# A first graph layer formed during the load of adj, with adj as the moving operand

### What does this kernel compute?

```python
# layer 0
adj = adj_matrix + jnp.eye(n); deg = jnp.sum(adj, axis=1); dinv = deg ** (-0.5)
x = node_feats @ W.T + b
x = (x - mean) / (std + 1e-06)          # over the rows, ddof=1
return (dinv[:, None] * adj * dinv[None, :]) @ x
# layer 1: softmax over the neighbours of adj * scores, then weights @ inputs
# layer 2: weights = where(dist < 1, exp(-(1/r - 1)^2 / 0.5), 0), which is 0 for values 0 and 1
# layer 3: relu(adj @ x @ gcn_w + gcn_b), layer norm, mamba block
```

### What does the change do?

The load and layer 0 become one block, `front`. The weights are standardised instead of the linear result, and for each group of four row tiles of adj the degrees, dinv and z are made during the load. A product of layer 0 is now a block of z as weights (three parts) and 512 columns of the transposed adj moving, so that it comes out transposed and is turned back at the end. From piece 26 on up to two such entries (three matmuls each) follow the transposes of a piece. VectorE evicts three of four pieces and ScalarE one, from two banks instead of four; ScalarE sums the bits of every piece. The degrees come from these sums. The proof that adj is binary is completed by a column of ones in layer 1's product, and one flag before layer 3 stands in place of the two.

```diff
-        slots = [z1f[:, i * PW:(i + 1) * PW] for i in range(6)] + [z2f[:, N + i * PW:N + (i + 1) * PW] for i in range(2)]
+        slots = [z2f[:, i * PW:(i + 1) * PW] for i in range(6)]
...
+        ENTRY_FROM = 26
+        DEG_AT, MUL_AT, HI_AT, RES_AT, MID_AT, LO_AT = 18, 20, 21, 22, 23, 24
+
+        def evicts_on_act(p):
+
+            return p % 4 == 1
...
+        early = [(g, k, jb) for g in range(NC - 1) for k in range(min(g, NC - 3) + 1)
+                 for jb in (range(4 * g + 4) if k == g else range(4 * g, 4 * g + 4))]
+        in_load = []
+        queue = list(early)
+        for p in range(NPIECES):
+            quota = 2 if p % 3 else 1
+            now = [e for e in queue[:quota] if p >= 16 * e[0] + ENTRY_FROM]
+            queue = queue[len(now):]
+            in_load.append(now)
+        after = queue + [(NC - 2, NC - 2, jb) for jb in range(4 * (NC - 1))]
+        after += [(NC - 1, k, jb) for k in range(NC - 1) for jb in range(T - 4, T)]
+        after += [(NC - 1, NC - 1, jb) for jb in range(T)]
...
+                def acc(k):
+                    return bank[2 + k if k < NC - 2 else k - (NC - 2)]
+
...
+                            sp.wait_ge(q_rdy, old + 1)
+                            sp.wait_ge(bits_sum, old + 1)
...
+                    def raw_linear(g):
+
+                        pe.wait_ge(xT_act if g % 2 == 0 else xT_dve, g // 2 + 1)
+                        if g == 0:
+                            pe.wait_ge(w_ev, 1)
+                        if g >= 2:
+                            pe.wait_ge(raw_read, g - 1)
+                        nc.tensor.matmul(bank[5 + g % 2][:, :], w0T[:, :], xT0[:, g * CH:(g + 1) * CH],
+                                         start=True, stop=True).then_inc(raw_ps, 1)
+
...
+                    def linear(g):
+
+                        if g == 0:
+                            pe.wait_ge(ws_ev, 2)
+                            pe.wait_ge(xT_act, NC // 2)
+                            pe.wait_ge(xT_dve, NC // 2)
+                        if g >= 2:
+                            pe.wait_ge(lin_act if g % 2 == 0 else lin_dve, g // 2)
+                        b = bank[3 + g % 2]
+                        nc.tensor.matmul(b[:, :], ones_f[0:1, :], brow.unsqueeze(1).broadcast_to([1, 4, P]),
+                                         start=True, stop=False)
+                        for q in range(4):
+                            last = nc.tensor.matmul(b[:, q * P:(q + 1) * P], xT0[:, (4 * g + q) * P:(4 * g + q + 1) * P],
+                                                    w0sT, start=False, stop=(q == 3))
+                        last.then_inc(lin_ps, 1)
+
+                    ready = [-1]
...
+                    def entry(g, k, jb):
+
+                        if g > ready[0]:
+                            ready[0] = g
+                            pe.wait_ge(f_z, g + 1)
+                            pe.wait_ge(at_act, evicts_act(16 * g + 15))
+                            pe.wait_ge(at_dve, evicts_dve(16 * g + 15))
+                        for part in range(3):
+                            z = z1[:, jb, part * D:(part + 1) * D]
+                            if jb // 4 == k:
+                                q = jb - 4 * k
+                                nc.tensor.matmul(acc(k)[:, :], z, at8[:, 4 * k:4 * k + 4, jb, :],
+                                                 start=(jb == 0 and part == 0), stop=False)
+                                last = nc.tensor.matmul(acc(k)[:, q * P:(q + 1) * P], z, ident_bf[:, :],
+                                                        start=False, stop=(jb == T - 1 and part == 2))
+                            else:
+                                last = nc.tensor.matmul(acc(k)[:, :], z, at8[:, 4 * k:4 * k + 4, jb, :],
+                                                        start=(jb == 0 and part == 0), stop=(jb == T - 1 and part == 2))
+                        if jb == T - 1:
+                            last.then_inc(f_mm, 1)
+
+                    def back(k):
+
+                        pe.wait_ge(f_ev, k + 1)
+                        for q in range(4):
+                            last = nc.tensor.transpose(acc(k)[:, q * P:(q + 1) * P], ytmp[k % 2][:, q * P:(q + 1) * P],
+                                                       ident[:, :])
+                        last.then_inc(f_bk, 1)
+
+                    pe.wait_ge(s_first, 16 * 3)
+                    pe.wait_ge(s_const, 2)
+                    nc.tensor.transpose(bank[7][:, 0:P], w0r, ident[:, :]).then_inc(w_tp, 1)
+                    for p in range(NPIECES):
+                        pe.wait_ge(q_rdy, p + 1)
+                        if p >= 2:
+                            if evicts_on_act(p - 2):
+                                pe.wait_ge(at_act, evicts_act(p - 2))
+                            else:
+                                pe.wait_ge(at_dve, evicts_dve(p - 2))
+                        for b in range(BLK):
+                            last = nc.tensor.transpose(bank[p % 2][:, :].bitcast(BF16)[:, b * P:(b + 1) * P],
+                                                       q01[:, p % 2, b * P:(b + 1) * P], ident_bf[:, :])
+                        last.then_inc(q_tp, 1)
+                        if p < NC:
+                            x_turned(p)
+                        if 1 <= p < 1 + NC:
+                            raw_linear(p - 1)
+                        if p == WS_AT:
+                            scaled_weights()
+                        if WS_AT + 1 <= p < WS_AT + 1 + NC:
+                            linear(p - WS_AT - 1)
+                        for e in in_load[p]:
+                            entry(*e)
+                    pe.wait_ge(at_act, evicts_act(NPIECES - 1))
+                    pe.wait_ge(at_dve, evicts_dve(NPIECES - 1))
+                    for e in after:
+                        entry(*e)
+                        g, k, jb = e
+                        if g == NC - 1 and jb == T - 1 and 1 <= k < NC - 1:
+                            back(k - 1)
+                        if k == NC - 1 and jb == 3:
+                            back(NC - 2)
+                    back(NC - 1)
...
+                    act.wait_ge(miss0, 1)
+                    for p in range(NPIECES):
+                        if p < NC and p % 2 == 0:
+                            act.wait_ge(p_tp, p + 1)
+                            nc.scalar.copy(xT0[:, p * CH:(p + 1) * CH], bank[3][:, :]).then_inc(xT_act, 1)
+                        a = slots[p % len(slots)]
+                        act.wait_ge(q_rdy, p + 1)
+                        nc.scalar.activation(a, a.bitcast(U32), ACT.Copy, scale=2.0 ** -23,
+                                             accum_out=miss[:, p:p + 1]).then_inc(bits_sum, 1)
+                        if evicts_on_act(p):
+                            act.wait_ge(q_tp, p + 1)
+                            if p // 16 in (5, 6):
+                                act.wait_ge(lin_ps, NC)
+                            if p // 16 == 7:
+                                act.wait_ge(f_z, 6)
+                            nc.scalar.copy(big[:, p * PW:(p + 1) * PW], bank[p % 2][:, :].bitcast(BF16), saturate=False)\
+                                .then_inc(at_act, 1)
+                        if WS_AT + 2 <= p < WS_AT + 2 + NC:
+                            lin_in(p - WS_AT - 2)
+                        for g in range(NC - 1):
+                            if p == 16 * g + HI_AT:
...
+                    def degrees(g):
+                        four = slice(4 * g, 4 * g + 4)
+                        dve.wait_ge(bits_sum, 16 * g + 16)
+                        seq(nc.vector.tensor_reduce(den[:, four], miss[:, 16 * g:16 * g + 16]
+                                                    .rearrange("p (r k) -> p r k", k=NP), AX_X, ALU.add))
+                        seq(nc.vector.tensor_scalar(deg[:, four], den[:, four], 1.0 / ONE_BITS, 2.0 ** 23, ALU.mult, ALU.add))
+                        nc.vector.tensor_scalar(deg[:, four], deg[:, four], 1.0 - 2.0 ** 23, None, ALU.add)\
+                            .then_inc(f_deg, 1)
+
+                    def z_mul(g):
+                        dve.wait_ge(f_dinv, g + 1)
+                        dve.wait_ge(lin_act if g % 2 == 0 else lin_dve, g // 2 + 1)
+                        nc.vector.tensor_tensor(v4(lin_at[g]), v4(lin_at[g]), bc(dinv[:, 4 * g:4 * g + 4], 4), ALU.mult)\
+                            .then_inc(f_res, 1)
+
+                    def z_res(g):
+                        dve.wait_ge(f_hi, 2 * g + 1)
+                        nc.vector.tensor_tensor(v4(lin_at[g]), v4(lin_at[g]), z1[:, 4 * g:4 * g + 4, 0:D], ALU.subtract)\
+                            .then_inc(f_res, 1)
+
+                    def z_lo(g):
+                        dve.wait_ge(f_hi, 2 * g + 2)
+                        nc.vector.tensor_tensor(z1[:, 4 * g:4 * g + 4, 2 * D:3 * D], v4(lin_at[g]),
```

(209 more changed lines are left out.)

396 lines of the change are left out of this document (122 added, 274 removed).

### Where does the old version spend its time?

One profiled execution on the slowest core, in us unless ns is written; L12 is line 12 of the kernel. 1 busy time (PEld: TensorE's weight loads), 2 busy tenths in 40 slices (PEclk: granted clock), 3 DMA queues, 4 the chain that ended last, 5 costly groups with the idle time before them and its releaser, 6 DMA issues.

```text
span 1282.9 us, 16979 instructions
## 1 busy us (share of the span) xinstructions
PE 1069.8 (83%) x5955; PEld 593.9 (46%) x5955; DVE 896.9 (70%) x1771; ACT 560.1 (44%) x1068; POOL 552.3 (43%) x517
## 2 busy tenths in 40 slices
PE   5567666699999499999898998989899897969674
PEld 3466666466666255555343433434344343323231
DVE  4888888553434568787702688597886969898984
ACT  5788888410000210000015474565665656767541
POOL 0000000200000000101001799989797988999993
PEclk9755665599999799999999899999899998888887
DMA  9789989000000000000001243334343333343431
GB/s 306 275 292 321 321 313 334 29 1 1 1 1 1 2 1 1 1 1 1 17 1 43 91 138 110 132 108 139 100 131 103 127 128 122 135 132 133 148 130 37
DMA packets 64396, 141.37 MB, mean 110 GB/s; under 512 B 8744, under 2 KB 13616, under 8 KB 64304
## 3 DMA queue, kind: packets, MB, share of 16 engines
q1 hardware_dynamic: 64304, 140.22, 32.3%
HBM read 137.57 MB, written 2.62 MB: 109 GB/s over the span
## 4 chain that ended last, share of the span: by engine, by line
PE 22%; issue 9%; DVE 9%; POOL 8%; ACT 2%; DVEq 0%; POOLq 0%; ACTq 0%
PE bank L1427 9%; PE bank L589 6%; POOL z L1581 3%; PE bank L1397 3%; DVE bank L1628 2%; POOL z L1589 2%; POOL big L1581 1%; DVE z L1635 1%; DVE bn L1594 1%; POOL big L1589 1%; PE bank L1412 1%; DVE bank L1642 1%; PE bank L1391 1%; PE bank L1403 1%; DVE big L1635 1%
## 5 line engine op out<-in xcount | busy, mean ns | idle before, releaser
L1581 POOL TENSOR_TENSOR z<-big 128x512 f32<-128x512 f32 x184 | 228.7, 1269 | 17.1 <-PE bank L1427 16.6
L1427 PE MATMUL bank<-z,ident 128*128 128x512 f32 x368 | 194.3, 663 | 44.8 <-DVE z L1635 39.2
L589 PE MATMUL bank<-big,z 128*128 128x512 fp8e4 x768 | 184.1, 387 | 6.6 <-PEq L597 3.9
L611 PE MATMUL bank<-z,big 128*128 128x387 bf16 x1024 | 171.7, 330 | 17.0 <-DVE z L663 17.0
L1539 ACT ACTIVATE bank<-big,alog 128x512 f32<-128x512 f32 x256 | 166.3, 684 | 37.6 <-DVE big L1617 24.1
L484 PE MATMUL bank<-z,big 128*128 128x384 bf16 x1024 | 173.6, 328 | 3.3 <-DVE z L538 3.3
L348 PE MATMUL bank<-ident_bf,q_mem 128*128 128x128 bf16 x1024 | 118.5, 288 | 65.4 <-DVE q_mem L398 65.3
L367 ACT CAST big<-bank 128x1024 fp8e4<-128x1024 bf16 x128 | 126.6, 1023 | 50.2 <-PE bank L348 50.0
L1628 DVE TENSOR_TENSOR_SCAN bank<-bank,state,z 128x512 f32<-128x512 f32 x94 | 116.4, 1279 | 38.7 <-ACT bank L1539 16.7
L611 PEld LDWEIGHTS bank<-z,big 128*128 128x128 fp8e4 x1024 | 99.8, 98 | 88.8 <-DVE z L663 17.4
L1427 PEld LDWEIGHTS bank<-z,ident 128*128 128x128 f32 x368 | 74.8, 210 | 137.7 <-DVE z L1635 64.7
(11 more groups left out here) (176 smaller groups left out, 1333.8 us busy)
## 6 DMA issues: line engine op xcount, KB each, us to landing
z<-in_adj_dram SPq DMA_DIRECT2D x128, 512.0 KB, 5.9
big<-bc_rows SPq DMA_DIRECT2D x256, 256.0 KB, 3.5
out_dram<-q_mem SPq DMA_DIRECT2D x8, 256.0 KB, 2.4
z<-in_L_gnn_conv_w_dram SPq DMA_DIRECT2D x1, 512.0 KB, 3.6
bc_rows<-big SPq DMA_DIRECT2D x8, 64.0 KB, 2.4
win<-in_L_gnn_w_in_dram SPq DMA_DIRECT2D x1, 256.0 KB
wout<-in_L_gnn_w_out_dram SPq DMA_DIRECT2D x1, 128.0 KB
w0T<-in_L_gnn_W_dram SPq DMA_DIRECT2D x1, 64.0 KB, 1.8
```

The lines of the kernel that those rows point to most:

```text
L589: last = nc.tensor.matmul(l3_bank(k)[:, :], z1[:, jb, part * D:(part + 1) * D], at8[:, 4 * k:4 * k + 4, jb, :], start=(i == 0), stop=(i == ...
L611: last = nc.tensor.matmul(bank[r % 8][:, 0:ZW - 1], at8[:, r, jb, :], z2[:, jb, 0:ZW - 1], start=(jb == 0), stop=(jb == T - 1))
L1427: nc.tensor.matmul(Y[h][:, :], ident[:, :], w_pairs[pair(t)][h], start=first_of_chunk(t), stop=last_of_chunk(t)).then_inc(m["summed"], 1)
L1581: nc.gpsimd.tensor_tensor(w_pairs[pair(t)][h], own(c)["dtu"][h], bs[t % BUFS], ALU.mult)\
```

### How fast was the old version?

| What | Value |
|---|---|
| time before, median of 3 | 1284.45 us (1284.28 to 1286.99) |
| the profiled execution | 1284.67 us, span 1282.9 us |
| last piece made binary, by VectorE | 231.62 us |
| first and last product of layer 0 | 247.29 and 423.15 us |
| first product of layer 1 | 440.11 us |
| TensorE busy in 25:120, 120:240, 240:410, 480:600 | 61.67, 77.62, 165.56, 120.00 us |
| VectorE busy in the same | 77.95, 96.58, 73.50, 96.40 us |
| ScalarE busy in the same | 77.70, 96.98, 9.89, 0.00 us |
| granted TensorE clock in the same | 0.66, 0.57, 0.97, 1.00 |
| share of the DMA engines in the same | 0.85, 0.82, 0.00, 0.00 |

### Did it help?

Change in run time: -4.3%.

The changed kernel takes 1229.87 us (median of 4, 1222.60 to 1236.17) against 1284.37 us before: ratio 0.957, interval 0.9499 to 0.964. The profiled execution is one of the longer two: 1235.63 us, span 1233.2 us.

| stretch | before | after | difference |
|---|---|---|---|
| start to the last piece being made binary | 231.6 | 267.7 | +36.1 |
| from there to layer 1's first product | 208.5 | 117.1 | -91.4 |
| from there to VectorE's first instruction of layer 3 | 196.2 | 203.3 | +7.1 |
| from there to the end | 646.6 | 645.0 | -1.6 |

The account below looks back on a forecast made before the run. Load and layer 0 stand one behind the other, the load paced by adj's transfers and the VectorE-TensorE loop. 1284.45 - 95 (behind the load) + 25 (load) + 8 (layer 1) gives about 1222 us, range 1198 to 1250.

Parts of the forecast that it names:

- 125 of 256 entries of three matmuls hidden: Layer 0's product inside the load: some 125 of 256 entries fill idle TensorE; 131 remain, 90 us.
- Behind the load: From the last binary piece to layer 1's first product: 208.5 us becomes about 113, 95 us gained.
- The tail of eviction, turning back, normalising and range: After layer 0's remaining entries, before layer 1: about 22 us where 17 passed before.
- The load: Loading adj: 25 us longer, with VectorE's added work, only two banks and up to two entries in TensorE's order.
- VectorE's eviction: During the load: VectorE evicts 96 pieces at about 1.2 us each.
- All of VectorE's work: During the load: binary pieces, evictions, statistics and z together take about 230 us without a single wait.
- the causes that the prediction named: For the load's 25 us: VectorE's added work, only two banks, and up to two entries in TensorE's order.
- The way to a slower kernel: In the load: TensorE stays at the lower clock, load grows by 110 us, about 1307 us; chance of slower 0.04.
- Layer 1: VectorE's copy for each of 32 tiles adds 6 us, the end of the proof 2: 8 us longer.

### Why was the prediction right, and which term was too small?

The prediction was 1222 us with a range of 1198 to 1250, and the measured median is 1229.87 us.

**The main cause of the outcome** is that 368 of the 768 matmuls of 512 columns of layer 0 now run while adj loads, in time in which TensorE otherwise waits for VectorE. It was forecast as 125 of 256 entries of three matmuls hidden, 131 left. The trace shows 123 and 133. With all of this product's matmuls put behind the load and nothing else changed, the stretch from the last piece to layer 1 grew from 117.1 to 204.5 us and the kernel took 1308.9 us, more than the 1282.4 of the kernel before on the same chip. So the other parts of the change together cost time, and the overlap more than pays for them. The moved matmuls cost the load almost nothing: between 88 and 240 us 86 pieces passed with them and 87 without.

**Behind the load** 113 us were forecast where 208.5 stood, a gain of 95 us. Measured: 117.1, a gain of 91.4. The tail of eviction, turning back, normalising and range was put at 22 us and took 19.5, from the end of the last product (365.4, when the last matmul, 0.22 us from 365.16, is over) to layer 1's first at 384.85. The rest, 97.7 us, holds the 133 entries, about 90 us at 0.225 us a matmul, the short matmuls for the diagonal, and waits for the turning back between groups.

**The load** was forecast 25 us longer and was 36.1 us longer in the profiled execution, 27.7 in another. This is the term that was too small. No row gives its 25 us: VectorE's work was added up to 230 us without a wait, and the 25 were set on top as an allowance for waits, two banks and the matmuls in TensorE's order. VectorE's eviction was priced rightly: 1024 elements were put at about 1.2 us and took 1.22. All of VectorE's work up to 268 us came to 215 us in place of 230. Behind 88 us, where VectorE was busy 164.93 of 180 us, the pace slowed from 1.65 to 1.76 us a piece, 11 us in all. That VectorE sets it is shown by letting ScalarE evict every third piece in place of every fourth: the pace went back to 1.66 us, while the kernel without the bias matmuls, at the same clock of 0.88 (88 to 240 us) but with the old split, had 1.75 (90 pieces in 157.2 us). The Trainium skill, "VectorE: DVE Perf Modes", section "Why PSUM operands drop a tier", says that an operand in PSUM caps an operation of VectorE at the mode that uses one read port, two 16-bit values at a time, and at the plain mode for float32. The trace agrees as far as it goes, in that the operand from PSUM is the slower one: 1.22 us for 1024 bf16 elements from PSUM, against 0.69 us for as many float32 elements from SBUF to bf16.

What the sum did not hold at all, and what made about half of the 36 us, is the float32 linear with its bias row, eight groups in eight pieces on end, each ahead of the next piece's transposes in TensorE's order. A piece with a group took 4.86 us at a granted clock of 0.50 (1.2 GHz) and 2.58 us at 1.00 (2.4 GHz), where 1.65 is the pace of the load before. Between 48 and 88 us this put the load 11 pieces behind, 18 us at the old pace. Four more were missing by 48 us, ahead of the linear, where x is turned and the statistics are formed; no run tests that part by itself. The 15 pieces together are 25 us. With the bias matmuls left out the load got through 21 pieces between 48 and 88 us, as before the change, in place of 10, and the kernel took 1214.8 us, though in that execution the clock had risen at 47 us, too, which is part of it. So the total of the load's term lay as near as it did partly by luck: the causes that the prediction named made 11 us of the 36, and a cause that it did not name made most of the rest.

**The way to a slower kernel** that was named, TensorE at its lower clock in the loop, up to 110 us, came true in one place only. (Its terms do not give that size: 1.4 us in each of 100 pieces are 140 us.) In the linear's stretch the clock stayed at 0.50 to 80 us, and it cost some 17 us against a run of the same instructions in which it was up from about 51 us (26 pieces against 35 by 88 us; 9 pieces are 15 us at the later pace). Where the moved matmuls run, the clock rose, 0.62, 0.83, 0.87 and 1.00 in the stretches from 88, 128, 168 and 208 us, and with it at 1.00 a piece's transposes took 0.61 us in place of 1.03. With those matmuls put behind the load it was 0.50 from 88 to 240 us, so the rise came with them.

**Layer 1** was forecast 8 us longer, for VectorE's copy in each of 32 tiles and the end of the proof, and is 7.1 us longer. Per tile the rows show 0.20 us from the new copy's start to the next instruction's, 6.4 us in 32 tiles; no run leaves the copies out. Layer 3 is unchanged within 1.6 us. The sum of the terms measured, 36.1 - 91.4 + 7.1 - 1.6, is -49.8, against a difference of the spans of -49.7.

### What carries over to other kernels?

Work that waits for a whole load can be cut by groups of what has landed and put into the idle time of an engine that the load keeps waiting; price it by what it leaves on the path behind (here 117.1 in place of 204.5 us), and price apart what making it ready adds to the engine that paces the load. Small preparatory work in float32 that stands in the same engine's order must be priced too, at the lower clock: eight groups of 4.1 us in a row cost the load more here than the 368 moved matmuls did. And when an engine paces a loop by a hair (1.76 against 1.65 us), moving one eviction in twelve to the neighbour is enough to give the transfers back their pace.

### What did the runs show of the hardware?

TensorE was busy in every one of the 34 us from 46 to 80 us, and the granted clock stayed at 0.50, its lower level. It had fallen between 40 and 42 us, and between 36 and 40 us TensorE had been busy 1.53 of 4 us (TensorE, its weight loads, VectorE, ScalarE, GpSimd busy; clock, DMA share, GB/s):

```profile
36.00:40.00 4.00, 1.53 (x22) 1.02 (x19) 4.00 (x7) 3.64 (x7) 0.00 (x0) 1.00 0.77 238
40.00:42.00 2.00, 0.63 (x7) 0.63 (x8) 1.90 (x6) 0.65 (x1) 0.87 (x1) 0.57 0.72 227
```

The durations bear the record out: the bias matmuls of a group took 2.07 us there and 1.12 where the clock was 1.00. In three executions of kernels that do not differ up to that point TensorE was busy without a gap from 46 us on, and the clock rose at about 51, at 66 and at 80 us; the last piece came at 250.9, 259.3 and 267.7 us. The Trainium skill, "TensorE: Matmul & The Clock Gate", section "What's actually happening", has the throttled state as the default, released by activity. That the clock rose in busy stretches agrees. But 34 us without a gap passed at the lower level in one execution, so activity alone did not set the moment here, and the measurement decides. What sets it no run here shows: in all three the stretch was float32 matmuls with the transposes of a piece between them.
